# Products on row groups in the first attention, folded query weights, routing inside the second attention, 15 static expert tiles and a dense last pass

**Trace summary.** The page is one execution under the profiler, slowest core; times in us unless marked ns, Lnnn a source line. Parts: engine busy times, 40 slices in busy tenths (PEclk is TensorE's granted clock), DMA queues, the critical chain, the costliest instruction groups (busy, mean ns, idle before and its releaser), DMA issues.

```text
span 209.3 us, 4066 instructions
## 1 busy us (share of the span) xinstructions
PE 184.1 (88%) x1300; PEld 131.6 (63%) x1301; DVE 123.1 (59%) x349; ACT 114.4 (55%) x381; POOL 70.6 (34%) x76
## 2 busy tenths in 40 slices
PE   0488999999999999878999999999888987799980
PEld 0434555555556565547999986887545636799880
DVE  2439787676676758645674324689568402455650
ACT  2516666676757666664404683569674023576740
POOL 4097994937163400000700000000004730266663
PEclk9999999999999999999999999999999996999998
DMA  4969999999999999000000000000000229941000
GB/s 102 298 167 172 114 113 115 131 132 136 305 387 328 304 266 230 22 5 0 3 0 0 3 0 0 0 5 0 0 2 28 101 77 242 299 110 30 22 21 10
DMA packets 26165, 22.40 MB, mean 107 GB/s; under 512 B 2513, under 2 KB 21368, under 8 KB 26146
## 3 DMA queue, kind: packets, MB, share of 16 engines
q1 hardware_dynamic: 24402, 20.32, 47.5%
q0 software_dynamic: 928, 1.58, 2.4%
q10 hardware_dynamic: 816, 0.26, 0.5%
HBM read 17.29 MB, written 5.46 MB: 109 GB/s over the span
## 4 chain that ended last, share of the span: by engine, by line
PE 67%; DMA 10%; DVE 7%; issue 6%; POOL 4%; ACT 3%; SPq 1%; POOLq 1%; ACTq 0%; DVEq 0%
PE bank L1012 15%; PE bank L951 13%; PE bank L1091 7%; DMA keys<-sorted_rows 6%; PE bank L1052 5%; PE bank L1126 4%; PE bank L1013 3%; DMA c<-in_ctx 3%; PE bank L1244 3%; PE bank L1103 3%; POOL sorted_rows L414 2%; PE bank L1253 2%; PE bank L1063 2%; PE bank L1059 2%; PE bank L1127 2%
## 5 line engine op out<-in xcount | busy, mean ns | idle before, releaser
L498 ACT ACTIVATE probs<-bank,neg_max 128x128 f32<-128x128 f32 x128 | 36.6, 370 | 19.5 <-DVE neg_max L721 16.4
L1012 PE MATMUL bank<-keys,xnT 128*128 128x512 f32 x64 | 36.4, 653 | 0.8 <-DVE xnT L697 0.8
L721 DVE TENSOR_REDUCE neg_max<-bank 128x4 f32<-128x512 f32 x32 | 22.1, 690 | 19.9 <-PE bank L1013 19.9
L345 POOL TENSOR_TENSOR keys<-cT,head_of 128x2048 f32<-128x2048 f32 (+1 forms) x11 | 29.3, 2674 | 11.6 <-ACT cT L470 7.1
L414 POOL DMA_INDIRECT sorted_rows<-x_rows,slot_i x8 | 7.9, 992 | 58.3 <-DVE x_rows L850 56.5
L427 POOL DMA_INDIRECT out_x<-tw,token_of x17 | 16.8, 985 | 20.2 <-DVE tw L911 11.3
L727 DVE COPY probsT<-bank 128x512 f32<-128x512 f32 x32 | 21.8, 680 | 0.9 <-PE bank L951 0.9
L951 PEld LDWEIGHTS bank<-ident,probs 128*128 128x128 f32 x128 | 15.6, 141 | 8.2 <-ACT probs L498 4.3
L1244 PE MATMUL bank<-tw 128*128 128x128 f32 x136 | 19.2, 287 | 0.2 <-ACT tw L597 0.2
L951 PE MATMUL bank<-ident,probs 128*128 128x128 f32 x128 | 19.2, 273 | 0.0
L1244 PEld LDWEIGHTS bank<-tw 128*128 128x128 f32 x136 | 17.6, 202 | 0.6 <-ACT tw L597 0.5
(11 more groups left out here) (172 smaller groups left out, 344.2 us busy)
## 6 DMA issues: line engine op xcount, KB each, us to landing
tw<-in_L_ffn_TW SPq DMA_DIRECT2D x16, 256.0 KB, 14.4
gate_up<-in_L_ffn_gate_up_proj SPq DMA_DIRECT2D x1, 4096.0 KB, 33.0
sorted_rows<-empty_row SPq DMA_DIRECT2D x1, 3212.5 KB, 28.2
early<-sorted_rows SPq DMA_DIRECT2D x1, 1290.0 KB, 7.9
keys<-sorted_rows SPq DMA_DIRECT2D x1, 1216.0 KB, 11.6
x<-in_x SPq DMA_DIRECT2D x2, 256.0 KB, 5.4
early<-in_mask_Bx1xSxS_ik SPq DMA_DIRECT2D x2, 256.0 KB, 6.5
early<-in_L_ffn_W SPq DMA_DIRECT2D x2, 256.0 KB
```

The lines of the kernel that those rows point to most:

```text
L345: pool.tensor_tensor(keys[b % 2][:, h:h + n, :], cT[:, b:b + 1, :].to_broadcast([P, n, P]), head_of[:, h:h + n].unsqueeze(2).to_broadcast( ...
L498: i = A(probs[s % 3][:, h, :], bank[s % 3][:, h * P:(h + 1) * P], ACT.Exp, bias=neg_max[:, s, h:h + 1])
L721: v.tensor_reduce(neg_max[:, s, :], in_bank(s % 3), X, ALU.max, negate=True).then_inc(sem["max_made"], 1)
L1012: mm(bank[s % 3][:], xnT[:, b, :], keys[b % 2][:, HG * g:HG * g + HG, :], start=True, stop=False)
```

**Old kernel.**

| | us |
|---|---|
| median of 3 runs | 211.9 |
| lowest and highest run | 210.99, 213.05 |
| span of the profiled execution | 209.3 |
| PE busy | 184.1 (88%) |
| DVE busy | 123.1 (59%) |
| ACT busy | 114.4 (55%) |
| POOL busy | 70.6 (34%) |

**Task.**

```python
# block 0: 16 heads of 8 features, no projections of q, k, v
energy = einsum("nqhd,nkhd->nhqk", ln(x) heads, ctx heads); energy = where(mask == 0, -1e22, energy)
x = x + tanh(g_xattn[0]) * (softmax(energy / sqrt(128)) @ ctx heads @ w_out.T + b_out)
# feed-forward 0: weights mixed for each sequence from 8 task matrices
g = mean_s(relu(ln(x) @ gate_w1.T + gate_b1) @ gate_w2.T + gate_b2)         # (8, 8)
mW1 = W1 + einsum("be,efh->bfh", g, TW1);  mW2 = W2 + einsum("be,ehf->bhf", g, TW2)   # F = 512
x = x + tanh(g_ffn[0]) * (gelu(ln(x) @ mW1.T + b1 + g @ Tb1) @ mW2.T + b2 + g @ Tb2)
# block 1: one head, causal
qh, kh, vh = ln(x) @ Wq.T + bq, ctx @ Wk.T + bk, ctx @ Wv.T + bv
x = x + tanh(g_xattn[1]) * softmax(causal(qh @ kh.T / sqrt(128))) @ vh
# feed-forward 1: each token goes to one of 16 experts, and to a shared one
logits = ln(x) @ w_router.T;  s = sigmoid(logits) at the largest, 0 elsewhere
gate, up = split((s * ln(x)) @ gate_up_proj[e]);  y = (up * silu(gate)) @ down_proj[e]   # F = 256
x = x + tanh(g_ffn[1]) * (shared(ln(x)) + y)
```

**Modification.**

- First attention: keys are masked to the head's place within a group of four (4 copies of a sequence's context, not 16), and the score product of a unit takes only the 32 feature rows of its four heads. Units go in pairs. From the third pair on, the mask products are four products of 32 rows by 32 columns each, and for the second unit of a pair they read a copy of the mask turned by 32 partitions. Transposed probabilities of a pair are copied in one instruction; the value products of two units accumulate into one output.
- The first loads and norms go in parts of 1, 3 and 4 sequences. The reciprocal roots of the norms of the first attention move to GpSimd.
- Second attention: query weights (their rows centred) and query bias are folded into the keys, so that scores come straight from the transposed `x`; VectorE then scales by the inverse deviation and adds bias and mask. The router's weights are centred too. Choice, ranks and slots are made in three groups (sequences 0 to 3, 4 and 5, 6 and 7) between the steps of the second attention, with extra small products between TensorE's waits.
- Each expert has a region of 1024 rows in DRAM, so that a slot is expert times 1024 plus rank; rows hold the normed input, the token and the score. All regions are filled with empty rows beforehand, in 17 loads, three outstanding at a time, as are the loads of the weights.
- 15 experts' first tiles are static; the sixteenth and all tiles beyond a first go through a loop of run-time length (at least one turn). Results are scattered to a buffer by token, loaded back densely, added to the residual and stored.

```diff
-    TILES = B * S // P + E1 - 1
-    MAX_INNER = (TILES - 2) // 4
-    MIN_INNER = 2
-    LOADED = 4 * MAX_INNER + 5
-    ROW = D + 1
-    RECORD = ROW + D
+    REGION = B * S
+    FIXED = E1 - 1
+    EXTRAS = B * S // P
+    ROW = D + 2
+    FILL_ROWS = 8
+    FILLS = REGION * E1 // (P * FILL_ROWS) + 1
+    TURNS = 3
+    EXPERTS_IN = 2 * E0 + E1 // 2 + E1 // 4
...
+        pair_T = ps("pair_T", 2)
+        bank = score_banks + [pair_T[:, 0:512], pair_T[:, 512:1024]] + [ps(f"bank{i}") for i in range(5, 8)]
+        sorted_rows = nc.dram_tensor("sorted_rows", (E1 * REGION + P, ROW), F32, kind="Internal").ap()
+        y_tok = nc.dram_tensor("y_tok", (B * S, D), F32, kind="Internal").ap()
...
+            sp.wait_ge(sem["mask_made"], 2)
+            load(mask_next[32:P, 4:8, :], mask_b[0:P - 32, 4:8, :], "mask_turned1")
+            load(mask_next[0:32, 4:8, :], mask_b[P - 32:P, 4:8, :], "mask_turned1")
...
             sp.wait_ge(sem["empty_made"], 3)
-            load(sorted_rows.rearrange("(t p) r -> p t r", p=P),
-                 empty_row[:, :].unsqueeze(1).to_broadcast([P, LOADED, RECORD]), "rows_filled")
+            regions = sorted_rows[0:E1 * REGION, :].rearrange("(p t r) d -> p t (r d)", p=P, r=FILL_ROWS)
+            for n in range(FILLS - 1):
+                load_in_turn(regions[:, n, :], empty_rows[:, :, :].rearrange("p r d -> p (r d)"))
+            load_in_turn(sorted_rows[E1 * REGION:E1 * REGION + P, :], empty_rows[:, 0, :])
 
             sp.wait_ge(sem["rows_sorted"], 16 * B)
+            tiles_in = sorted_rows[0:E1 * REGION, :].rearrange("(e t p) d -> t p e d", e=E1, p=P)[0]
             for i in range(len(LOADS)):
                 lo, hi = LOADS[i]
-                load(sorted_in[:, lo:hi, :], sorted_rows[lo * P:hi * P, 0:ROW].rearrange("(t p) r -> p t r", p=P),
-                     f"tiles_loaded{i}")
-                lo, hi = ACC_LOADS[i]
-                load(acc_in[:, lo:hi, :], sorted_rows[lo * P:hi * P, ROW:RECORD].rearrange("(t p) d -> p t d", p=P),
-                     f"acc_loaded{i}")
-            sp.wait_ge(sem["tiles_made"], 1)
-            inner = sp.value_load(inner_i[0:1, 0:1], min_val=MIN_INNER, max_val=MAX_INNER)
-
-            for slot in y_scattered:
-                sp.wait_ge(slot, 16 * inner + 16)
-            sp.sem_inc(sem["fours_scattered"], 1)
-            sp.wait_ge(sem["last_scattered"], 16)
+                load(sorted_in[:, lo:hi, :], tiles_in[:, lo:hi, :], f"tiles_loaded{i}")
+            sp.wait_ge(sem["loops_made"], 1)
+            for j in range(EXTRAS):
+                row = sp.value_load(extra_row_i[0:1, j:j + 1], min_val=0, max_val=E1 * REGION)
+                load(sorted_in[:, E1 + j, :], sorted_rows[bass.ds(row, P), :], "extras_loaded")
+
+            loops = sp.value_load(loops_i[0:1, 0:1], min_val=1, max_val=EXTRAS)
+            sp.wait_ge(sem["y_scattered"], 16 * FIXED)
+            sp.wait_ge(sem["x_scattered"], 16 * loops)
+            sp.sem_inc(sem["all_scattered"], 1)
+            for n in (0, 2):
+                load(y_back[:, 2 * n:2 * n + 2, :], y_by_row[:, 2 * n:2 * n + 2, :], f"y_loaded{n}")
+            for n in (0, 2):
+                sp.wait_ge(sem["out_made"], n + 1)
...
+                pool.tensor_tensor(keys[b % 2], cT[:, b:b + 1, :].to_broadcast([P, HG, P]),
+                                   quad_of[:, :].unsqueeze(2).to_broadcast([P, HG, P]), ALU.mult
+                                   ).then_inc(sem["keys_made"], 1)
...
+            centred(w_t[:, WQ, :], w_raw[:, WQ, :], SCALE).then_inc(sem["wq_centred"], 1)
+            pool.wait_ge(sem["wq_centred"], 1)
+            centred(w_small[0:E1, 1, :], w_small[0:E1, 1, :], 1.0).then_inc(sem["router_centred"], 1)
...
+            wait_in_turn(pool, EXPERTS_IN + FILLS)
             for b in range(B):
-                pool.wait_ge(sem["rows_scaled"], b + 1)
-                pool.wait_ge(sem["acc_made"], b + 1)
+                pool.wait_ge(sem["routed"], 1 if b < 4 else b // 2)
...
+            def scatter_rows(rows, token, done):
+
+                pool.indirect_dma_start(
+                    out=y_tok, in_=rows, in_offset=None, bounds_check=B * S - 1, oob_is_err=False,
+                    out_offset=bass.IndirectOffsetOnAxis(ap=token.bitcast(U32), axis=0)
+                ).then_inc(done, 16)
+
+            for t in range(FIXED):
+                pool.wait_ge(sem["y_ready"], t + 1)
+                scatter_rows(y_out[t], sorted_in[:, t, D:D + 1], sem["y_scattered"])
...
+            def probs_T_out(q):
+                v.wait_ge(sem["probs_T"], 2 * q + 2)
+                if q >= 2:
+                    v.wait_ge(sem["heads_out"], 2 * q - 2)
+                v.tensor_copy(probsT[q % 2].rearrange("p h t -> p (h t)"), pair_T[:]).then_inc(sem["probs_T_out"], 1)
+
...
+            def scaled_max(b):
+                v.wait_ge(*rstd3_made(b))
+                v.wait_ge(sem["scores1"], b + 1)
+                step(v.scalar_tensor_tensor(out=p1[:, b, :], in0=bank[4 + b % 2][:, 0:P], scalar=rstd[:, 2, b:b + 1],
+                                            in1=padr[:, b, :], op0=ALU.mult, op1=ALU.add))
+                v.tensor_reduce(neg_max1[:, b:b + 1], p1[:, b, :], X, ALU.max, negate=True).then_inc(sem["max1_made"], 1)
...
+            def route_choice(q):
+                lo, hi = GROUP[q]
+                group = slice(lo, hi)
+                v.wait_ge(sem["logits"], q + 1)
+                v.wait_ge(sem["consts_made"], 11)
+                top = v.tensor_reduce(logit_max[:, group], in_group(q, 0), X, ALU.max)
...
+            def route_slots(q):
+                group = slice(*GROUP[q])
+                v.wait_ge(sem["ranks"], q + 1)
+                step(v.tensor_tensor(tmp_be[:, group, :], in_group(q, 64), one_hot_b[:, group, :], ALU.mult))
+                step(v.tensor_reduce(rank[:, group], tmp_be[:, group, :], X, ALU.add))
+                v.scalar_tensor_tensor(out=slot_i[:, group], in0=choice[:, group], scalar=float(REGION), in1=rank[:, group],
+                                       op0=ALU.mult, op1=ALU.add).then_inc(sem["routed"], 1)
...
+            with v.Fori(1, loops + 1) as i:
+                v.tensor_copy(token_x[:], sorted_in[:, bass.ds(i + (FIXED - 1), 1), D:D + 1].rearrange("p a d -> p (a d)"
+                                                                                                   ).bitcast(I32)
+                              ).then_inc(sem["vector_step"], 1)
+                v.wait_ge(sem["tile_y"], FIXED + i)
+                v.tensor_scalar(y_out[FIXED], bank[7][:, 0:P], tgate[:, 3:4], None, ALU.mult).then_inc(sem["y_ready"], 1)
+                v.wait_ge(sem["extras_loaded"], 16 * EXTRAS)
+                v.tensor_tensor(xs_in[1][:], sorted_in[:, bass.ds(i + FIXED, 1), 0:D].rearrange("p a d -> p (a d)"),
+                                sorted_in[:, bass.ds(i + FIXED, 1), D + 1:D + 2].rearrange("p a d -> p (a d)"
+                                                                                           ).to_broadcast([P, D]), ALU.mult
+                                ).then_inc(sem["tile_copied"], 1)
+                v.wait_ge(sem["tile_silu"], FIXED + 1 + i)
+                v.wait_ge(sem["tile_up"], FIXED + 1 + i)
+                v.tensor_tensor(act_T[1].rearrange("p c t -> p (c t)"), bank[5][:, 0:F1], silu_g[1], ALU.mult
+                                ).then_inc(sem["tile_act"], 1)
+                v.wait_ge(sem["x_scattered"], 16 * i)
+
+            for n in range(4):
+                v.wait_ge(sem[f"y_loaded{n}"], 16)
+                v.tensor_tensor(y_back[:, 2 * n:2 * n + 2, :], x[:, 2 * n:2 * n + 2, :], y_back[:, 2 * n:2 * n + 2, :], ALU.add
+                                ).then_inc(sem["out_made"], 1)
...
-            for s in range(STEPS):
-                if s < UNITS:
-                    b, g = divmod(s, UB)
-                    pe.wait_ge(sem["keys_made"], g + 1 if b == 0 else UB + b)
-                    if s == UNITS // 2:
-                        pe.wait_ge(*pre_emptied("xn", 1))
-                        pe.wait_ge(sem["mask_made"], 2)
-                    if s >= 3:
-                        pe.wait_ge(sem["probs_made"], s - 2)
-                    mm(bank[s % 3][:], xnT[:, b, :], keys[b % 2][:, HG * g:HG * g + HG, :], start=True, stop=False)
-                    mm(bank[s % 3][:], ident_b[:], mask_b[:, b:b + 1, :].to_broadcast([P, HG, P]), start=False,
-                       stop=True).then_inc(sem["scores"], 1)
-                b = chain_row(s, 2 * UB)
-                if b is not None:
...
+            def scores(p):
+
+                b = p // 2
+                if p == B:
+                    pe.wait_ge(*pre_emptied("xn", 2))
+                    pe.wait_ge(sem["mask_turned1"], 32)
+                if p == 2:
+                    pe.wait_ge(*pre_emptied("xn", 1))
+                    pe.wait_ge(sem["mask_turned0"], 32)
+                for u in (2 * p, 2 * p + 1):
+                    if u >= 4:
```

(263 more changed lines are left out.)

1476 lines of the change are left out of this document (847 added, 629 removed).

**Effect.** The kernel now needs 13.4% less time.

The changed kernel takes 183.5 us (median of 4 runs, 182.08 to 185.91), the kernel before 212.12 us beside it (210.99 to 213.05): a ratio of 0.866, 95% interval 0.858 to 0.873. The ratio leaves out one slow run, 185.91 us. The profiled execution has a span of 182.6 us, against 209.3 us.

The account below looks back on a forecast made before the run. The prediction took TensorE to bound the first attention, where most of the change acts, with VectorE setting the pace afterwards. Its terms summed as 212 - 13 - 3 - 3 - 5 = 188 us, range 177 to 200 us.

Parts of the forecast that it names:

- First attention, forecast 13 us less: First attention: score and mask products on different row groups run side by side; 1.95 us a unit with waits, 13 us saved.
- VectorE then sets the pace: First attention: VectorE, with 1.67 us of work a unit, becomes the limit; 1.95 us a unit with its waits.
- Start, 3 us less: Start of the kernel: it waits for one sequence of context instead of four; 3 us off.
- Between the attentions, 3 us less: Between the attentions: query projection and normalisation leave the chain, VectorE gets a copy and routing arithmetic; 3 us off.
- Tail, 5 us less: Last logits to end, 58 us: accumulator load goes, scatters start early, against static tiles, loop and dense pass; net 5 us off.
- the loop: Tail: the run-time loop has at least one serial turn, costing about 5 us.
- The way to the other side: Whole kernel: row groups run serially, first attention keeps 2.35 us a unit, routing and tail lengthen; 218 us. Slower by over 1%: 0.06.

**Why the prediction was right.**

The time, 183.5 us, was forecast as 188 us with 177 to 200 us as the range. The kernel got 28.6 us faster for two main causes. In the first attention TensorE, full before and after, needs 7.06 us instead of 9.36 us for the four units of a sequence (a unit is four heads), and that stage got 15.5 us shorter; of the 2.30 us, 1.53 lie in the score products, which now run two at a time. In the tail, routing in groups lets row scatters go early, and the first expert product comes 11.6 us after the last logits instead of 22.3 us.

- **First attention, forecast 13 us less, measured 15.5 us.** The mechanism was right: two score products of 32 rows on different row groups take 1.06 us together; both on one group, or over all 128 rows, they take 1.72 to 1.91 us. The size of it was not. The forecast took a score and a mask product at 1.14 + 0.38 = 1.52 us a unit, from the busy times of their groups, and half of that, 0.7 us, as the saving. These busy times overlap: from start to start the two held TensorE for 1.13 us a unit, and now hold it for 0.72 us, 0.41 us less. The masks in quadrants have almost no share in that (with whole masks the kernel took 183.84 us). What the forecast did not name brought the rest: the value products, of which eight in a row take 0.57 us where two lots of four take 0.71 us, and transposes. A unit went from 2.34 to 1.76 us, 0.58 us less.
- **What each part is worth over the stretch of 15.5 us.** With all 128 rows in the score products 6.5 us are lost. With the masks whole and the rows full, splitting the value products cost another 3.8 us. Without the extra products ahead of the first transposes the first two pairs take 3.7 us longer, in score products of 2.01 us instead of 1.1 us; the forecast gave those extra products no price. If these add up, 1.5 us are left, which no run took back; in the steady rows they are score products issued one by one and twice as many transposes of head outputs. Three pairs in which GpSimd holds the chain cost 2.9 us, and the forecast has no such wait.
- **"VectorE then sets the pace" at 1.95 us a unit: wrong.** The pace is 1.76 us. TensorE is busy for 19.98 of 20 us and VectorE for 17.35 us, 1.53 us a unit instead of the 1.67 us assumed. That the stage came out near its forecast is partly luck: too large a saving on TensorE (0.7 us, not 0.58) was cut down by a limit of VectorE that did not bind.
- **Start, 3 us less: measured 3.9 us** to the first score product. The forecast gave the smaller first load as the reason. The extra products are not the reason: without them the first score product starts at 7.53 us, not 8.10.
- **Between the attentions, 3 us less: wrong.** From the first feed-forward output to the last logits it is 29.4 us before and 29.3 us after, and the way there got 2.9 us longer. The query products left the second attention, but four products of 0.86 us or more for the folded keys and biases now stand in the open ahead of the mixing. The emptier second attention also lets TensorE's clock fall to half unless it is fed: without the extra products there and at the start the kernel takes 191.26 us, and 4.1 us of that are lost from the second attention to the first expert product.
- **Tail, 5 us less: measured 10.1 us.** The forecast counted the tail from 151.4 us; the last logits of the kernel before end at 152.6 us, so it was 56.7 us, and it is 46.6 us now. The forecast set some 15 us of gain (the large load gone, scatters sent early, both hidden only in part) against 5 us for the run-time loop and 5 us for the dense pass. The gain was about right: 10.1 us net and 5.7 us for the dense pass (177.77 us without it) make 15.8 us. The term that failed is the loop. It made one turn, and its scatter began 1.3 us after the last static one, as static scatters do (1.3 to 1.6 us apart), so the turn cost nothing beyond a tile. Most of the gain is the order of the scatters: with all eight held back until the last slots are known, the kernel took 191.04 us, 7.5 us more. The tiles and their scatters took 25.2 us, not 31.0 us: one tile fewer, scatters 1.42 us apart on average and not 1.61, and 3.9 us, not 5.3, from the first expert product to the first of them.
- **The way to the other side, 218 us if row groups do not overlap.** Its first attention kept 2.35 us a unit, so it gave up all 13 us. With the overlap gone, by all rows or by a common group, the kernel took 189.26 and 192.21 us, 5.8 and 8.7 us more. Of the other parts of the 218 us, 3 us more for routing in the second attention and a tail 6 us longer, the first did not show there (29.3 us against 29.4), although the way to it got 2.9 us longer, and the tail got 10.1 us shorter.

**What to carry to other kernels.**

Where TensorE is full with products that use few rows of the array, put neighbours on different row groups and issue them back to back. Price a group of products from its start to the start of the next group, not by its busy time: here the busy times gave 1.52 us a unit for what held TensorE 1.13 us. When a stage loses TensorE work, look at the granted clock behind it: here the waits that opened up halved it for some 15 us. After a change that packs TensorE tighter, look for the engine that now holds single pairs up; here it was GpSimd, for 2.9 us. Price each part of a reordering by what it lets start sooner, not by the work that it removes: here holding eight scatters back for the last of three groups cost 7.5 us, more than giving up the overlap of all score products did (5.8 us).

**What the runs showed of the hardware.**

- Two float32 products of 512 columns take 1.06 us on different groups of 32 rows, and 1.91 us on the same group (with 32-by-32 mask products ahead of them, as in the changed kernel). The Trainium skill ("TensorEngine Tiling (Array Packing)", Key Properties) says that different tiles can load weights and multiply in parallel; these runs agree.
- Eight value products of 32 columns in a row cover 0.57 us, four alone 0.35 us, so by an estimate from these two each run of them has 0.13 us that does not depend on their number. The same section says that a change of the tiling mode drains TensorE, which would explain such a fixed part; no run here isolates it. Two score products of all 128 rows also take 1.91 us behind mask products of 32 by 32 and 1.72 us behind mask products of 128 by 128.
- In the kernel without extra products the row of the granted clock says 1.00 from 0 to 15 us, yet pairs of score products took 2.01 us at 7.60 and 11.51 us, where they later took 1.06 us. The row of the clock does not show this slow start; with extra products ahead of them the first pair took 1.11 us. The Trainium skill ("TensorE: Matmul & The Clock Gate", Seeing it yourself) warns that the clock's events in a trace can be unreliable. The clock row and the durations disagree here; no run shows why.
- In the second attention the clock's fall does show: 0.50 from 130 to 145 us once the extra products are gone, after TensorE had been busy for 4.24 of the 5 us before (4.97 of 5 us with the extra products).
- The wait for GpSimd in the first attention can bring it about too. The kernel with its scatters held back has the same first attention; there the clock was 0.78 from 35 to 40 us and 0.88 from 40 to 45 us, and one pair took 5.52 us instead of 4.34 us. In the changed kernel's own trace it stayed at 1.00.
